# Weight rows of the second feed-forward fetched in plain order instead of by gathers, the down rows ordered by one-hot products, row scales spread from step-zero columns

### What is the reference?

```python
x = x + _L0_xattn_ref(_layernorm(x), ctx, fside, fside, Wq, Wkv, Wout, bout)  # 32 heads of 8, axial rope
x = x + _L0_ffn_ref(_layernorm(x), w_gate, w_up, w_down)    # ternary weights, Hadamard turned, I = 1024
x = x + _L1_xattn_ref(_layernorm(x), ctx, mask, Wq, Wk, Wv, Wo)   # 16 heads of 128, 8 of keys
x = x + _L1_ffn_ref(_layernorm(x), w_gate, w_up, w_down, up_index, down_index)

def _reorder_quantize_x(x, idx):
    scale = jnp.max(jnp.abs(x)) / GLOBAL_DIV
    xr = (x / scale)[:, idx]
    scale_x = jnp.max(jnp.abs(xr), axis=1, keepdims=True) / FP8_MAX
    return (_fp8(xr / scale_x), scale_x, scale)

def _qlinear(qx, scale_x, scale, W, idx, out_idx=None):
    Wr = W[:, idx]
    w_scale = jnp.max(jnp.abs(Wr), axis=1, keepdims=True) / FP8_MAX
    qw = _fp8(Wr / w_scale)
    y = qx * scale_x @ (qw * w_scale).T * scale
    return y if out_idx is None else y[:, out_idx]

def _L1_ffn_ref(x, w_gate, w_up, w_down, up_index, down_index):   # I = 704
    qx, sx, sc = _reorder_quantize_x(xf, up_index)
    g = _qlinear(qx, sx, sc, w_gate, up_index, out_idx=down_index)
    u = _qlinear(qx, sx, sc, w_up, up_index, out_idx=down_index)
    qt, st, sct = _reorder_quantize_x(silu(g) * u, down_index)
    return _qlinear(qt, st, sct, w_down, down_index).reshape(B, S, H)
```

### What was edited?

The three fp8 weights are loaded in the order in which they lie in memory, by six plain transfers behind the other loads. What the gathers did for gate and up is dropped (the hidden columns stay in plain order). For the down weight, GpSimd makes one-hot matrices `OH` of the down index; TensorE counts with them how often each row is used (`count_rows8`, `count_used8`), rows that are not used are zeroed, and the rounded down rows are ordered by products with the counted one-hots (`gather_down8`). The up scales are set to zero or kept by the second count. Row and column scales are spread by products whose stationary operand is one column repeated with step zero. The same form replaces the array of identity columns. The front makes the first normalised tiles before the rope arguments. The rounding's sums move from GpSimd to VectorE, which also takes the maxima of the down columns earlier. Zero fills are written as f32, and two of them move to VectorE.

```diff
+                sp.dma_start(idx[:, :], ins["idx"]).then_inc(idx_loaded, 16)
+                sp.dma_start(iota[:, :], ins["iota"].rearrange("(a n) -> a n", a=1).to_broadcast([P, R1 * P])).then_inc(idx_loaded, 16)
...
+                whole = P * (R1 - 1)
+                for n, name in enumerate(("Wg1", "Wu1", "Wd1T")):
+                    sp.dma_start(W8[n][:, 0:R1 - 1, :], ins[name][0:whole, :].rearrange("(r p) n -> p r n", p=P)).then_inc(w8_loaded[n], 16)
+                    sp.dma_start(W8[n][0:ROWS1[-1], R1 - 1, :], ins[name][whole:I1, :]).then_inc(w8_loaded[n], 16)
...
-                pool.dma_start(uidx[:, :], ins["uidx"]).then_inc(idx_loaded, 16)
-                pool.dma_start(didx[:, 0:R1 - 1], ins["didx_whole"]).then_inc(idx_loaded, 16)
-                pool.dma_start(didx[0:ROWS1[-1], R1 - 1:R1], ins["didx_rest"]).then_inc(idx_loaded, 16)
-                pool.dma_start(iota[:, :], ins["iota"]).then_inc(idx_loaded, 16)
...
-                for a in (KR, QR):
-                    p.memset(a[:, :, :, 5:8:2, :].rearrange("p t h s d -> p (t h) s d"), 0.0).then_inc(padded, 1)
...
+                pool.wait_ge(arg_ready, 1)
+                p.memset(QT[0:STRIP0, :, :, 1, :].bitcast(F32).rearrange("p t g n -> p (t g) n"), 0.0).then_inc(padded, 1)
...
-                pool.wait_ge(idx_loaded, 64)
-                for r, rows in enumerate(ROWS1):
-                    p.indirect_dma_start(ddidx[0:rows, r:r + 1], None, ins["didx_table"], bass.IndirectOffsetOnAxis(didx[0:rows, r:r + 1], 0)).then_inc(dd_loaded, 16)
-                pool.wait_ge(pool_set, 7)
-                for r, rows in enumerate(ROWS1):
-                    p.indirect_dma_start(W8[2][0:rows, r, :], None, ins["Wd1T"], bass.IndirectOffsetOnAxis(didx[0:rows, r:r + 1], 0)).then_inc(w8_loaded[2], 16)
-                pool.wait_ge(dd_loaded, 16 * R1)
-                for n, name in ((0, "Wg1"), (1, "Wu1")):
-                    for r, rows in enumerate(ROWS1):
-                        p.indirect_dma_start(W8[n][0:rows, r, :], None, ins[name], bass.IndirectOffsetOnAxis(ddidx[0:rows, r:r + 1], 0)).then_inc(w8_loaded[n], 16)
+                pool.wait_ge(ut_ready, DC)
+                pool.wait_ge(packed_ready, 2 * TILES)
+                for r in range(R1):
+                    p.tensor_scalar(OH[:, r, :], iota[:, :], idxf[:, DC + r:DC + r + 1], None, ALU.is_equal).then_inc(oh_ready, 1)
 
                 pool.wait_ge(sel_ready, 2)
                 for n in range(2):
-                    pool.wait_ge(w8_loaded[n], 16 * R1)
+                    pool.wait_ge(w8_loaded[n], 32)
                     p.tensor_tensor(W8[n][:, :, :], W8[n][:, :, :], sel[:, :].unsqueeze(1).to_broadcast([P, R1, D]), ALU.mult).then_inc(w8_sel, 1)
-
-                for n in range(2):
-                    pool.wait_ge(wi8_ready, n + 1)
-                    pool.wait_ge(ternary_ready, 1)
-                    for r in range(R1):
-                        last = p.tensor_scalar(diagw[:, n, r, :], ident[:, :], ws8[:, n, r:r + 1], None, ALU.mult)
-                    last.then_inc(diagw_ready, 1)
 
                 for n in range(4):
                     pool.wait_ge(k1_ready, n + 1)
                     p.tensor_copy(KT1b[:, 2 * n:2 * n + 2, :, :].rearrange("p k t c -> p (k t c)"),
                                   KT1[:, 2 * n:2 * n + 2, :, :].rearrange("p k t c -> p (k t c)")).then_inc(k1b_ready, 1)
 
-                for n in range(3):
-                    if n == 2:
-                        pool.wait_ge(wdrow_ready, 1)
-                        p.tensor_tensor(W8[2][:, :, :], W8[2][:, :, :], wdrow[:, 1, :].unsqueeze(1).to_broadcast([P, R1, D]), ALU.mult).then_inc(wd8_scaled, 1)
-                    pool.wait_ge(e8_ready, n + 1)
-                    p.tensor_tensor(W8[n][:, :, :], W8[n][:, :, :], e8[n][:, :, :], ALU.add).then_inc(w8_added, 1)
-                    pool.wait_ge(w8_added, n + 1)
-                    p.tensor_tensor(q8[n][:, :, :], W8[n][:, :, :], e8[n][:, :, :], ALU.subtract).then_inc(q8_ready, 1)
+                pool.wait_ge(w8_loaded[2], 32)
+                pool.wait_ge(sel8_ready, 1)
+                pool.wait_ge(ternary_ready, 2)
+                for r in range(R1):
+                    last = p.tensor_scalar(W8[2][:, r, :], W8[2][:, r, :], sel8[:, r:r + 1], None, ALU.mult)
+                last.then_inc(wd_sel, 1)
+                pool.wait_ge(cnt82_made, 1)
+                pool.wait_ge(oh_ready, R1)
+                for r in range(R1):
+                    p.tensor_scalar(OH[:, r, :], OH[:, r, :], cnt8[:, r:r + 1], None, ALU.mult).then_inc(ohc_ready, 1)
...
+                    if n == 1:
+                        dve.wait_ge(cnt82_ready, 1)
+                        v.scalar_tensor_tensor(ws8u[:, :], cnt82[:, :], 1.0, ws8[:, 1, :], ALU.min, ALU.mult)
                     v.reciprocal(wi8[:, n, :], ws8[:, n, :]).then_inc(wi8_ready, 1)
 
                 def power_of_two(n):
                     w, e = (a[:, :, :].rearrange("p c n -> p (c n)") for a in (W8[n], e8[n]))
                     if n == 2:
-                        dve.wait_ge(wd8_scaled, 1)
+                        dve.wait_ge(wdrow_ready, 1)
+                        link(v.tensor_tensor(W8[2][:, :, :], W8[2][:, :, :], wdrow[:, 1, :].unsqueeze(1).to_broadcast([P, R1, D]), ALU.mult))
                     else:
                         dve.wait_ge(w8_scaled, R1 * (n + 1))
                     link(v.tensor_scalar(e.bitcast(I32), w.bitcast(I32), EXPONENT, None, ALU.bitwise_and))
-                    v.tensor_scalar(e, e, FP8_LEAST, FP8_RND, ALU.max, ALU.mult).then_inc(e8_ready, 1)
+                    link(v.tensor_scalar(e, e, FP8_LEAST, FP8_RND, ALU.max, ALU.mult))
+
+                def add_power(n):
+                    w, e = (a[:, :, :].rearrange("p c n -> p (c n)") for a in (W8[n], e8[n]))
+                    link(v.tensor_tensor(w, w, e, ALU.add))
+
+                def take_power(n):
+                    w, e, q = (a[:, :, :].rearrange("p c n -> p (c n)") for a in (W8[n], e8[n], q8[n]))
+                    v.tensor_tensor(q, w, e, ALU.subtract).then_inc(q8_ready, 1)
 
                 def down_maxima8():
-                    dve.wait_ge(w8_loaded[2], 16 * R1)
+                    dve.wait_ge(wd_sel, 1)
                     v.tensor_reduce(colmax[:, :], W8[2][:, :, :].rearrange("p r n -> p n r"), AXX, ALU.max, apply_absolute_value=True).then_inc(colmax_ready, 1)
 
                 def scale_down8():
                     dve.wait_ge(wdT_made, 1)
...
-                    link(v.reciprocal(wd8[:, 1, :], wd8[:, 0, :]))
-                    for n in range(2):
-                        for c in range(DC):
-                            last = v.tensor_scalar(diag[:, DC * n + c, :], ident[:, :], wd8[:, n, c:c + 1], None, ALU.mult)
-                    last.then_inc(diag_ready, 1)
+                    v.reciprocal(wd8[:, 1, :], wd8[:, 0, :]).then_inc(wd8_ready, 1)
...
+                for t in tiles:
+                    ln_norm(0, t, X)
                 rope_arguments()
                 dve.wait_ge(ident_loaded, 16)
                 v.tensor_copy(identb[:, :], ident[:, :]).then_inc(const_ready, 1)
-                for t in tiles:
-                    ln_norm(0, t, X)
                 rope_tables()
...
+                down_maxima8()
                 mix_halves0(0)
...
+                scale_down8()
                 add_feed_forward0(0)
...
-                for n in range(2):
-                    power_of_two(n)
-                down_maxima8()
-                scale_down8()
+                power_of_two(2)
+                add_power(2)
+                take_power(2)
                 for g in range(SLOTS):
                     for t in tiles:
                         maxima1(t, g)
                         if g == SLOTS - 1:
                             hold_maxima1(t)
-                power_of_two(2)
+                    if g == 0:
+                        power_of_two(0)
+                        add_power(0)
+                    if g == 1:
+                        take_power(0)
+                        power_of_two(1)
+                    if g == 2:
+                        add_power(1)
+                        take_power(1)
...
+                def down_counts():
+                    act.wait_ge(cnt8_made, 1)
+                    s.activation(cnt8[:, :], bank(5)[:, 0:R1], ACT.Copy)
+                    s.activation(none8[:, :], bank(5)[:, 0:R1], ACT.Relu, scale=-1.0, bias=ones[:, 0:1]).then_inc(none_ready, 1)
+                    act.wait_ge(none_ready, 1)
+                    s.activation(sel8[:, :], none8[:, :], ACT.Copy, scale=-1.0, bias=1.0)
+                    s.activation(sel8b[:, :], none8[:, :], ACT.Copy, scale=-1.0, bias=1.0).then_inc(sel8_ready, 1)
+                    act.wait_ge(cnt82_made, 1)
+                    s.activation(cnt82[:, :], bank(5)[:, 8:8 + R1], ACT.Copy).then_inc(cnt82_ready, 1)
+
+                def down_gathered(b):
+                    act.wait_ge(wdp_made, b + 1)
```

(145 more changed lines are left out.)

49 lines of the change are left out of this document (24 added, 25 removed).

### What did one profiled run look like?

The page is one execution under the profiler, slowest core; times in us unless marked ns, Lnnn a source line. Parts: engine busy times, 40 slices in busy tenths (PEclk is TensorE's granted clock), DMA queues, the critical chain, the costliest instruction groups (busy, mean ns, idle before and its releaser), DMA issues.

```text
span 208.2 us, 2892 instructions; the slowest of 8 cores (191.9 to 208.2 us)
## 1 busy us (share of the span) xinstructions
PE 155.3 (75%) x1105; PEld 114.4 (55%) x1105; DVE 134.6 (65%) x275; ACT 99.3 (48%) x169; POOL 88.4 (42%) x80
## 2 busy tenths in 40 slices
PE   6609911100987997978899985879999999998773
PEld 2206600000675875854786563658788988883331
DVE  4796800002698897689999699892260980849991
ACT  2318600002667667479987674043766233282311
POOL 8997777730092000001990029965039000020660
PEclk9999965555589998799999999589999999999999
DMA  5999524320000005992000000000000000000001
GB/s 119 274 348 311 147 89 115 99 63 0 3 0 3 0 5 176 248 319 68 0 0 3 0 2 0 0 0 3 0 3 0 0 3 0 0 0 2 0 3 50
DMA packets 8016, 12.78 MB, mean 61 GB/s; under 512 B 1426, under 2 KB 6290, under 8 KB 7746
## 3 DMA queue, kind: packets, MB, share of 16 engines
q1 hardware_dynamic: 6434, 9.90, 15.4%
q0 software_dynamic: 1152, 2.30, 4.4%
q10 hardware_dynamic: 416, 0.39, 0.7%
HBM read 12.33 MB, written 0.26 MB: 60 GB/s over the span
## 4 chain that ended last, share of the span: by engine, by line
PE 44%; DVE 25%; another core or an unknown queue 13%; ACT 9%; DMA 3%; issue 2%; POOL 2%; SPq 0%; ACTq 0%
PE psum L1352 5%; PE psum L1260 4%; PE psum L1337 4%; PE psum L1322 4%; PE psum L1299 3%; DMA freq<-in_freq 3%; DVE ternary L659 2%; PE psum L1359 2%; DVE diag L672 2%; DVE turns L455 2%; PE psum L1173 2%; PE psum L1286 2%; PE psum L1226 2%; ACT QT L900 1%
## 5 line engine op out<-in xcount | busy, mean ns | idle before, releaser
L395 POOL TENSOR_SCALAR ternary<-ident,ws 128x128 f32<-128x128 f32 x12 | 8.9, 756 | 34.5 <-DVE wi L650 34.5
L1359 PE MATMUL psum<-warm,onesb 128*128 128x512 bf16 x75 | 21.6, 430 | 1.6 <-POOL eps L345 1.6
L503 DVE COPY work<-psum 128x1024 bf16<-128x1024 bf16 x2 | 1.4, 686 | 24.7 <-remote 24.7
L1299 PE MATMUL psum<-xnT,Wq 128*128 128x256 f32 x64 | 16.5, 415 | 0.5 <-ACT xnT L875 0.5
L871 ACT ACT_TABLE_LOAD x11 | 14.1, 1283 | 2.0 <-issue 1.8
L1352 PE MATMUL psum<-heads,work 128*128 128x256 f32 x64 | 15.0, 380 | 0.0
L1299 PEld LDWEIGHTS psum<-xnT,Wq 128*128 128x128 f32 x64 | 13.1, 211 | 2.7 <-issue 0.7
L902 ACT ACTIVATE work<-psum 128x1024 bf16<-128x1024 bf16 x2 | 2.0, 1022 | 26.4 <-remote 26.4
L1359 PEld LDWEIGHTS psum<-warm,onesb 128*128 128x128 bf16 x75 | 7.5, 108 | 10.0 <-issue 2.8
L1352 PEld LDWEIGHTS psum<-heads,work 128*128 128x128 f32 x64 | 11.7, 190 | 1.3
L414 POOL TENSOR_TENSOR ternary<-ternary 128x704 f32<-128x704 f32 x1 | 1.7, 1671 | 24.7 <-DVE ternary L705 24.7
(11 more groups left out here) (245 smaller groups left out, 450.6 us busy)
## 6 DMA issues: line engine op xcount, KB each, us to landing
Wq<-in_Wq SPq DMA_DIRECT2D x1, 2048.0 KB, 11.9
heads<-in_Wo SPq DMA_DIRECT2D x1, 2048.0 KB, 17.8
ternary<-in_Wg0T SPq DMA_DIRECT2D x1, 1024.0 KB, 9.3
ternary<-in_Wu0T SPq DMA_DIRECT2D x1, 1024.0 KB, 11.3
ternary<-in_Wd0T SPq DMA_DIRECT2D x1, 1024.0 KB
kv<-in_Wk SPq DMA_DIRECT2D x1, 512.0 KB
kv<-in_Wv SPq DMA_DIRECT2D x1, 512.0 KB
X<-in_x SPq DMA_DIRECT2D x1, 256.0 KB, 4.1
```

The lines of the kernel that those rows point to most:

```text
L395: last = p.tensor_scalar(diagw[:, n, r, :], ident[:, :], ws8[:, n, r:r + 1], None, ALU.mult)
L1299: last = mm(bank(n % 2)[:, D * i:D * (i + 1)], Wq1[:, c, HD1 * h:HD1 * (h + 1)], xnT[:, c, :, :].rearrange("p t n -> p (t n)"), start=(c = ...
L1359: mm(bank(b), onesb[:, :], warm[:, :], start=True, stop=True)
```

### How fast was the old version?

| | |
|---|---|
| time, median of 3 runs | 218.39 us (209.26 to 222.46) |
| span of the profiled execution, slowest core | 208.2 us (cores 191.9 to 208.2) |
| span, median of cores 0 to 3 / 4 to 7 | 192.8 us / 206.2 us |
| busy: TensorE, VectorE, ScalarE, GpSimd | 155.3, 134.6, 99.3, 88.4 us |
| transfers by the hardware queue / by GpSimd's gathers | 9.90 MB / 2.30 MB |
| chain that ended last | PE 44%, DVE 25%, another core or an unknown queue 13%, ACT 9% |

### Did it help?

The kernel now needs 10.4% less time.

| | before | after |
|---|---|---|
| time, median | 214.3 us (209.3 to 222.5, 4 runs) | 191.5 us (187.0 to 194.4, 4 runs) |
| ratio | | 0.896, 95% interval 0.889 to 0.903 |
| span of the profiled execution | 208.2 us (cores 191.9 to 208.2) | 185.2 us (cores 180.2 to 185.2) |
| busy: TensorE, VectorE, ScalarE, GpSimd | 155.3, 134.6, 99.3, 88.4 us | 159.0, 133.5, 99.4, 59.6 us |

The account below looks back on a forecast made before the run. The prediction took GpSimd's gathers, stalling the engines before the first scores, as the largest piece. Minus 24, 2 and 4, plus 4, 3 and 1 took 218.4 to 196 us, a warmer TensorE to 194; 182 to 207 held 8 in 10.

Parts of the forecast that it names:

- The main cause: Before the first scores: GpSimd's gathers, not the bytes, hold instructions back; about 24 of 26.4 us should go.
- the spread of the identity: In the front: the copy that spread the identity, 1.80 us, leaves the chain; minus 2 us in the sum.
- The counting products: Between last scores and projection: 72 added products, at most 5.5 us, partly in TensorE's idle time; plus 4 us.
- a warmer TensorE: After the gap: TensorE may run warmer and give 2 us more, taking 196 to 194 us.
- the column maxima moved ahead: First feed-forward: the column maxima (2.79 us) move into this stage, called as tight; the sum has plus 3 us.
- the diagonals: Second attention: the four diagonal products, 3.92 us, leave the chain; minus 4 us in the sum.
- zero for all else: Second attention: ordering products (about 5 us), six sums moved to VectorE and maxima moved ahead count zero together.
- products in f32: Last feed-forward's down products, now in f32: plus 1 us.

### Why was the prediction right, and which of its terms were not?

**The main cause.** The prediction took the gathers, not the bytes, to hold back the other engines in a 26 us stretch before the first scores, and 24 us to go with them. That is what the runs show. Of the kernel before, core 7's first scores began at 52.5 us. With its 24 gathers replaced by six plain transfers and nothing else changed they began at 28.1 us (on core 4, its slowest), and the kernel took 185.4 and 185.8 us instead of 210: 24.4 us. With gathers put back in the changed kernel it took 204 us instead of 187. With the weight gathers held back until the turning of the first queries was done, the gap moved with them, into the scores, where ScalarE stood for 19.5 us, and the kernel took 207.7 to 209.0 us. With plain transfers of the same rows from GpSimd's queue there was no gap. The gain of the change, 23 us of 208, is the gap, and the rest of the change together does not add to it: the kernel before with plain loads alone is 1 to 3 us under the changed kernel, though it does not order the down rows.

**What the prediction did not see in it.** It read the gap on the slowest core and took it for the kernel's. It is that of four cores, all of one die; core 0 ran the same gathers and waited 1.33 us at the same copy. The slowest core sets the time, but a gap on one die can give only what the other die leaves. In the profiled execution before, cores 0 to 3 had no gap and took 191.9 to 193.3 us, at a granted clock of about 0.8 from 60 us on; had they stayed there, they and not 208 minus 24 us would have set the time. In the changed kernel they ran at 0.95 to 0.96 and took 182.2 to 185.2 us. That this clock came up was luck as far as the prediction goes, which has no term for it, and no run shows what sets it. Spans of all cores would have told of both: a median of 192.8 us on one die and 206.2 on the other. The forecast of 194 us also started from 218.4 us, the median of three executions; with a fourth it was 214.3, against 191.5 after. So what can be judged is the difference, forecast as 22 to 24 us and measured as 23.

**The front, minus 2 us for the spread of the identity.** The sign was right and the size too small: with the gathers gone first scores began at 28.1 us, with the whole change at 23.6, so the front's other changes bring 4.5 us on the slowest cores, and 6.2 us between the medians of the eight (27.4 and 21.2). The copy of 1.80 us is the lesser part of it. VectorE's arguments of the rope ran from 7.0 to 14.8 us in the kernel before and from 6.8 to 8.5 in the changed one: an operation on 16 elements per partition had taken 3.58 us beside a zero fill of GpSimd of 3.50 us, and takes 0.17 us now that the fill comes later and is half as long. No run changed the front's parts one by one.

**The counting products, plus 4 us, and 2 us for a warmer TensorE.** Two groups of 36 products took 1.05 and 1.09 us, with ScalarE's little copies between them 2.8 us on the chain. The price was too high because each product was taken like one with 128 columns (76 ns); these have one column and took 29 ns. Yet the stage from first scores to the projection grew by only 0.2 us (30.1 to 30.4), because the warmer TensorE gave its part back. In the kernel before, this stage took 29.9 to 30.1 us on the cores behind the gap, which entered it at a granted clock of 0.50, and 27.7 to 27.8 us on cores 0 to 3, which had no gap and the full clock there. The changed kernel took 29.6 to 30.5 us. How much is the clock's is not shown cleanly: with plain loads alone the stage took 27.7 us on three cores and 29.6 to 30.7 on five, some of these at the full clock throughout.

**The first feed-forward, plus 3 us (the column maxima moved ahead): this is the step that failed.** (The sum has its plus 3 without a line of working; the maxima, 2.79 us in the rows, are the only term of that size.) The stage grew by 7.8 us, from 39.5 to 47.3; against the other three cores that had the gap, which took 38.1 us, by 8.5 to 9.5. The maxima took 2.84 us and lie on the chain, as forecast. What was left out is that GpSimd now works beside VectorE there for 24.1 us (5.5 of masking down rows, 15.1 of scaling one-hots by their counts, 3.5 of copies), where it worked 11.4 us before. VectorE's two operations of the third ternary weight took 1.93 and 1.19 us instead of 1.29 and 0.74, and a product of six elements took 0.83 us, which takes 0.17 alone. With the scaling left out the stage took 44.1 us. The Trainium skill, in SBUF — State Buffer, section "SBUF: two separate sides", says that VectorE and GpSimd arbitrate for one pair of ports by a lock that is held for a whole instruction, and that some VectorE operations have to wait for it. The traces agree: the stretched operations shrink back when GpSimd's are gone, the maxima beside them stay at 2.84 us in both kernels, and the operation on 16 elements in the front ended with GpSimd's fill, at 13.1 and 13.0 us. Of the other 4.6 us of the stage, 2.84 are the maxima. The rest is spread over several places, which no run separated: VectorE's operations of the second ternary weight, beside GpSimd's copies (1.63 and 0.98 us instead of 1.22 and 0.69); two more product groups of 0.4 and 0.9 us; and TensorE, which stood 3.2 us for VectorE and then had a granted clock of 0.59 for 4.2 us.

**The second attention, minus 4 us for the diagonals and zero for all else.** It gave 3.9 us (38.2 to 34.3), the size forecast, but not for the reason given. Of the 3.92 us of the four diagonal products only 1.1 are their own work (0.275 us each); the first of them took 3.34 us beside a sum of GpSimd over a whole weight that took 3.44. Two more of VectorE's operations stood there in the same way, one for 4.08 us where its like took 0.96, and one on two elements per partition for 2.71 us where its like took 0.17. So the six sums that moved from GpSimd to VectorE, which the prediction held to be a load on VectorE, took 1.76 us each there, fitted before and between the score maxima, and freed it of these waits. The ordering of the down rows took 36 products in 3.93 us, near the 5 forecast, and the maxima (2.79 us) had moved ahead.

**The tail, plus 1 us for products in f32.** It grew by 1.8 us, 47.8 to 49.6. The last six products took 1.17 us instead of 0.93, and there are two such groups. The rest may be the granted clock's, 0.96 in this stage instead of 1.00, which no run shows by itself: a core of the kernel before that had 0.97 there took 49.2 us.

In sum, stage by stage from the front to the tail, the prediction had -26, +4, +3, -4 and +1, together -22 and -24 with the clock; the spans show -28.9 (-24.4 the gap and -4.5 the rest), +0.2, +7.8, -3.9 and +1.8, together -23.0. The large term carried it. The smaller ones missed by up to 5 us each and cancelled.

**What stays open.** Why the gathers stop the engines of only one die, and by which path. On the slowest core of the kernel before TensorE's transposes came one in one to three microseconds with nothing to wait for, and ScalarE and VectorE stood still. With the gathers put back and with them held back those two stood in the same way, and in all three the last such wait ended 2 to 7 us after the last gather was issued. Neither other traffic nor GpSimd's queue as such is needed for it. Whether it is the indirection itself or the 21.5 us of issuing that eighteen gathers take, against 9.6 for the plain transfers, is not parted. No run tells which resource they share.

### What carries over to other kernels?

When several engines stand still together and the chain names another core or an unknown queue, lay GpSimd's gathers over that stretch and look at the spans of all cores before trusting any other reading; here eighteen gathers of up to 128 KB, whose bytes took 4% of the transfer engines' time, cost 24 us. Look at the granted clock of the cores without the gap too: they set the time when it is gone. Fetch rows in plain order and fix the order where it is cheap: this kernel pays for it with 72 one-column products (2.8 us) and 36 of 256 columns (3.9 us). And when work moves to GpSimd or away from it, price what VectorE does beside it, not only GpSimd's own time: 15 us of GpSimd work that stood on no chain cost 3.2 us, and a fill of 3.5 us held up an operation of 0.17 us until it was over. A short operation with a long time in the rows is the sign: ask what GpSimd did just then before taking its time as its price.

### What did the runs show of the hardware that was not expected?

- Gathers issued by GpSimd held up TensorE, ScalarE and VectorE on the four cores of one die (VectorE for 16 to 25 us in all, in one wait or in several) and on none of the other, in the three profiled executions that have them; the spans of all their executions fit that. Which die it was differed between two chips.
- The same rows by plain transfers from the same queue stopped nobody; four cores then ran at a granted clock of 0.84 to 0.87 and took 193.4 to 196.1 us, against 181.9 to 183.7 at 0.94 to 0.97. The kernel with SyncE's plain loads did the same in one execution of four.
- VectorE's operations on 2 and 16 elements per partition, 0.17 us alone, took 2.71 and 3.58 us beside a sum and a fill of GpSimd of 3.42 and 3.50 us, and ended with them.
- A one-column product with a 128 x 128 bf16 stationary operand took 29 ns (36 in 1.05 us).
- GpSimd's multiplication of 128 x 768 bf16 elements by a column took 2.5 us (six in 15.13 us), and the comparison that makes a one-hot of that size 2.2 us (six in 13.12).
